# Gate to layer 1 of a convolution chain: chunks of 5, 5 and 4 row pairs, other PSUM banks, early clearing of the sums, pointwise chunks between depthwise ones

### Which function is being tuned?

```python
# layer 0, after the window attention
t = softmax(conv(x, wt, pad=1), axis=1)                      # 8 gate channels
x = silu(bn(conv(t, wp), gp, bp)) + x                        # gate, 1x1
for dw, ga, ba, pw, gb, bb in ((dw1, ...), (dw2, ...)):
    x = silu(bn(conv(x, dw, pad=1, groups=32), ga, ba))      # depthwise 3x3
    x = silu(bn(conv(x, pw), gb, bb))                        # pointwise 1x1
# layer 1
for _ in range(3):
    t = relu(conv3x3(x, w1) + b1)
    x = x + (1/3) * (conv3x3(t, w2) + b2)
x = relu(x)
```

### What does the change do?

The gate's chunks of 7, 4 and 3 pairs become 5, 5 and 4, and those of the four following stages follow suit. The output projection (line 748) and its two VectorE additions use the same list. In the gate matmuls the loop over column parity q becomes the outer one. The PSUM banks are given out anew: the sums of layer 1 are in banks 0 and 1, its hidden maps in 2 and 3, and the stages before use 2 to 7. The two clearing matmuls move into the stretch of idle matmuls before depthwise 1, of which 8 are left of 12. The first pointwise chunk no longer waits for the preparation; the third one waits for its reads of PSUM. Depthwise 2 and pointwise chunks alternate on TensorE, with ScalarE in the same order. VectorE clears the border rows of the hidden map before the end of the preparation. The tile of the pairs is 256 elements longer.

```diff
@@ -61,18 +61,19 @@
 HPAIRS = PAIRS + 1
 
 
-GATE_CHUNKS = [(0, 7), (7, 4), (11, 3)]
-DW_CHUNKS = [(0, 7), (7, 4), (11, 4)]
-HID_CHUNKS = [(0, 6), (6, 4), (10, 4)]
-X_CHUNKS = [(0, 6), (6, 4), (10, 5)]
+GATE_CHUNKS = [(0, 5), (5, 5), (10, 4)]
+DW_CHUNKS = [(0, 5), (5, 5), (10, 5)]
+HID_CHUNKS = [(0, 4), (4, 5), (9, 5)]
+X_CHUNKS = [(0, 4), (4, 5), (9, 6)]
 X_SPLIT = [8, 7, 6, 5]
 H_SPLIT = [8, 7, 6]
 L1_CHUNK = len(GATE_CHUNKS)
 X_FIRST = 2
 
 
-WO_BANKS, WP_BANKS, DW1_BANKS, DW2_BANKS = [6, 7], [4, 5, 3], [1, 0, 6], [7, 6, 4]
-PW1_BANKS, PW2_BANKS = [4, 0, 2], [0, 6, 4]
+WO_BANKS, WP_BANKS, DW1_BANKS, DW2_BANKS = [6, 7], [4, 5, 3], [6, 7, 3], [4, 5, 4]
+PW1_BANKS, PW2_BANKS = [4, 6, 2], [6, 2, 4]
+SUM_BANKS, L1_BANKS = [0, 1], [2, 3]
 
 C1_FIRST, C1_EDGE = X_SPLIT[STEPS] - 1, 4
 C1_MID = CROWS - C1_FIRST - C1_EDGE
@@ -272,7 +273,7 @@
         wv_sb, xwin = wv_x[:, 0:MID], wv_x[:, MID:]
         xp = sb("x_parity", [128, NPIX])
         G = sb("qk_product", [128, 128])
-        arena = sb("keys_and_wv_then_pairs", [128, QUARTERS * NWIN * KVW + 256])
+        arena = sb("keys_and_wv_then_pairs", [128, QUARTERS * NWIN * KVW + 512])
         kvz = arena[:, 0:QUARTERS * NWIN * KVW].rearrange("p (b w c) -> p b w c", b=QUARTERS, w=NWIN)
         sx = sb("scores", [128, GROUPS, SLOTS, 64])
         srow = sb("score_rows", [128, GROUPS, 3, SLOTS])
@@ -763,8 +764,8 @@
             pe.wait_ge(S["gt_ev"], 1)
             wp = W["wp"].rearrange("p (b m) -> p b m", b=QUARTERS)
             for k, (first, n) in enumerate(GATE_CHUNKS):
-                for h, b, r, at in quarter_parts(first, n):
-                    for q in range(2):
+                for q in range(2):
+                    for h, b, r, at in quarter_parts(first, n):
                         for p in range(2):
                             to, o = 64 * h + 32 * p, 32 * (2 * p + q)
                             out = psum[to:to + 32, WP_BANKS[k], SIDE * at:SIDE * (at + r.stop - r.start)]
@@ -784,13 +785,13 @@
                                               start=(x == 0 and not onto_seed), stop=(x == 2), skip_group_check=True)
                 return mm
 
-            def turned(src, pack, h, pieces, bk, onto_zero=False):
+            def turned(src, pack, h, pieces, bk):
 
                 for own, at, pair, n in pieces:
                     to = MAIN[h] if own == "main" else NEXT[h]
                     q = MAIN[h]
                     mm = nc.tensor.matmul(psum[to, bk, SIDE * at:SIDE * (at + n)], pack[q, q], src[q, in_chunk(pair, n)],
-                                          start=not onto_zero, stop=True, skip_group_check=True)
+                                          start=True, stop=True, skip_group_check=True)
                 return mm
 
             def x_wait(chunk):
@@ -812,7 +813,10 @@
                     pe.wait_ge(S["x_dve"], chunk - L1_CHUNK - 1)
 
 
-            idle(12, 0)
+            idle(8, 0)
+            for bk in SUM_BANKS:
+                nc.tensor.matmul(psum[:, bk, :], zeros[:, 0:128], zeros[:, 0:1].to_broadcast([128, 512]),
+                                 start=True, stop=True, skip_group_check=True)
             pe.wait_ge(S["in_dw1"], 16)
             def depthwise1(k):
                 x_wait(k)
@@ -824,7 +828,7 @@
                 pe.wait_ge(S["dw1_act"], k + 1)
                 for h in range(2):
                     pieces = tile_pieces(h, *HID_CHUNKS[k], PAIRS, DW_CHUNKS, HPAIRS, (h, 1 - h))
-                    mm = turned(dw_map, W["pw1"], h, pieces, PW1_BANKS[k] + h, onto_zero=(k == 2))
+                    mm = turned(dw_map, W["pw1"], h, pieces, PW1_BANKS[k] + h)
                 mm.then_inc(S["pw1_mm"], 1)
 
             def depthwise2(k):
@@ -841,34 +845,33 @@
 
             depthwise1(0)
             depthwise1(1)
-            pe.wait_ge(S["prep_done"], 1)
             pointwise1(0)
             depthwise1(2)
-            for bk in (2, 3):
-                nc.tensor.matmul(psum[:, bk, :], zeros[:, 0:128], zeros[:, 0:1].to_broadcast([128, 512]),
-                                 start=True, stop=True, skip_group_check=True)
             pointwise1(1)
-            pointwise1(2)
             pe.wait_ge(S["in_dw2"], 16)
             pe.wait_ge(S["hid_pad"], 1)
-            for k in range(3):
-                depthwise2(k)
-            for k in range(3):
-                pointwise2(k)
+            depthwise2(0)
+            pe.wait_ge(S["prep_sb"], 7)
+            pointwise1(2)
+            depthwise2(1)
+            pointwise2(0)
+            depthwise2(2)
+            pointwise2(1)
+            pointwise2(2)
 
 
             for step in range(STEPS):
                 pe.wait_ge(S["in_w1"], 16)
                 for k, (first, n) in enumerate(two_chunks(H_SPLIT[step], HPAIRS)):
                     x_wait(L1_CHUNK + 2 * step + k)
-                    conv_pairs(X, XPAIRS, W["w1"], first, n, k).then_inc(S["l1_c1"], 1)
+                    conv_pairs(X, XPAIRS, W["w1"], first, n, L1_BANKS[k]).then_inc(S["l1_c1"], 1)
                 pe.wait_ge(S["in_w2"], 16)
                 for k, (first, n) in enumerate(two_chunks(X_SPLIT[step + 1], PAIRS)):
                     pe.wait_ge(S["hid_act"], len(HID_CHUNKS) + 2 * step + k + 1)
                     pe.wait_ge(S["hid_dve"], 2 * step + k + 1)
                     pe.wait_ge(S["seed_act"], 2 * step + k + 1)
                     pe.wait_ge(S["seed_dve"], 2 * step + k + 1)
-                    conv_pairs(HID, PAIRS, W["w2"], first, n, 2 + k, onto_seed=True).then_inc(S["l1_c2"], 1)
+                    conv_pairs(HID, PAIRS, W["w2"], first, n, SUM_BANKS[k], onto_seed=True).then_inc(S["l1_c2"], 1)
 
 
 
@@ -1320,6 +1323,10 @@
             nc.vector.tensor_copy(V2[0:96, 10:11], psum[0:96, 2, 3:4]).then_inc(S["prep_sb"], 1)
             nc.vector.tensor_copy(V2[:, 8:10], psum[:, 2, 1:3]).then_inc(S["prep_sb"], 1)
             nc.vector.tensor_tensor(V2[:, 7:8], psum[:, 2, 0:1], vcol("d3b"), ALU.add).then_inc(S["prep_sb"], 1)
+            dve.wait_ge(S["hid_act"], 1)
+            for h in range(2):
+                op = nc.vector.memset(HID[h][96 * h:96 * h + 32, (PAIRS - 1) * h, 1:1 + SIDE], 0.0)
+            op.then_inc(S["hid_pad"], 1)
             dve.wait_ge(S["prep_sb"], 7)
             nc.vector.tensor_scalar(sel_kb[:, :], W["sel"][:, 96:128], V2[:, 9:10], None, ALU.mult
                                     ).then_inc(S["prep_done"], 1)
@@ -1330,10 +1337,6 @@
             nc.vector.tensor_copy(identb[:, :], ident[:, :]).then_inc(S["identb"], 1)
 
 
-            dve.wait_ge(S["hid_act"], 1)
-            for h in range(2):
-                op = nc.vector.memset(HID[h][96 * h:96 * h + 32, (PAIRS - 1) * h, 1:1 + SIDE], 0.0)
-            op.then_inc(S["hid_pad"], 1)
             dve.wait_ge(S["x_main"], 2 * L1_CHUNK + 1)
             for h in range(2):
                 op = nc.vector.memset(X[h][MAIN[h], (XPAIRS - 1) * h, 1:1 + SIDE], 0.0)
...
@@ -1357,7 +1360,7 @@
                 for k, (first, n) in enumerate(two_chunks(H_SPLIT[step], HPAIRS)):
                     dve.wait_ge(S["l1_c1"], 2 * step + k + 1)
                     for kind in (0, 1, 2) if k == 0 else (0, 1):
-                        dst, src, bias = hidden(1, kind, first, n, psum[:, k, 0:n * SIDE])
+                        dst, src, bias = hidden(1, kind, first, n, psum[:, L1_BANKS[k], 0:n * SIDE])
                         op = nc.vector.tensor_scalar(dst, src, bias, 0.0, ALU.add, ALU.max)
                     op.then_inc(S["hid_dve"], 1)
                     if k == 0 and step > 0:
...
@@ -1698,11 +1701,13 @@
             hidden_out(0)
             depthwise1_out(2)
             hidden_out(1)
+            depthwise2_out(0)
             hidden_out(2)
-            for k in range(3):
-                depthwise2_out(k)
-            for k in range(3):
-                x_out(k)
+            depthwise2_out(1)
+            x_out(0)
+            depthwise2_out(2)
+            x_out(1)
+            x_out(2)
 
             def seed(step, m, first, n):
 
...
```

More of the change, by code:

```diff
@@ L1347, in seed @@
                     dve.wait_ge(S["x_dve"], 2 * step)
-                dst, src, bias = seeded(1, first, n, 2 + m)
+                dst, src, bias = seeded(1, first, n, SUM_BANKS[m])
                 nc.vector.tensor_scalar(dst, src, float(STEPS), bias, ALU.mult, ALU.add).then_inc(S["seed_dve"], 1)
@@ L1369, in _ @@
                     dve.wait_ge(S["l1_c2"], 2 * step + k + 1)
-                    moves = [new_x(1, next_row, first, n, 2 + k) for next_row in (False, True)]
+                    moves = [new_x(1, next_row, first, n, SUM_BANKS[k]) for next_row in (False, True)]
                     if k == 1:
-                        moves.append(edge_x(0, n, 2 + k))
+                        moves.append(edge_x(0, n, SUM_BANKS[k]))
                     for dst, src in moves:
@@ L1712, in seed @@
                     act.wait_ge(S["x_act"], 2 * step)
-                dst, src, bias = seeded(0, first, n, 2 + m)
```

(7 more changed lines are left out.)

### Where does the old version spend its time?

The page is one execution under the profiler, slowest core; times in us unless marked ns, Lnnn a source line. Parts: engine busy times, 40 slices in busy tenths (PEclk is TensorE's granted clock), DMA queues, the critical chain, the costliest instruction groups (busy, mean ns, idle before and its releaser), DMA issues.

```text
span 138.2 us, 3813 instructions; the slowest of 8 cores (137.1 to 138.2 us)
## 1 busy us (share of the span) xinstructions
PE 125.8 (91%) x1618; PEld 74.9 (54%) x1619; DVE 88.0 (64%) x215; ACT 72.4 (52%) x151; POOL 32.6 (24%) x50
## 2 busy tenths in 40 slices
PE   6995698998989899999999989999898999899981
PEld 4753576666546544445444967474357665245530
DVE  6579923175830066785884454795895974997972
ACT  4757950066655659784884034452211842976500
POOL 8819800000000000000000886200295005403000
PEclk9999999999999999999999999999999999999998
DMA  3794400006128000000000000000000000224001
GB/s 117 143 292 189 112 5 5 0 5 174 59 31 331 3 0 0 0 0 5 0 0 5 0 5 0 5 0 0 0 5 0 2 5 0 50 71 121 0 5 58
DMA packets 3840, 6.23 MB, mean 45 GB/s; under 512 B 752, under 2 KB 2608, under 8 KB 3824
## 3 DMA queue, kind: packets, MB, share of 16 engines
q1 hardware_dynamic: 3600, 5.58, 14.0%
q0 software_dynamic: 192, 0.40, 1.1%
q10 hardware_dynamic: 32, 0.01, 0.1%
HBM read 4.98 MB, written 0.20 MB: 38 GB/s over the span
## 4 chain that ended last, share of the span: by engine, by line
PE 76%; DVE 14%; ACT 4%; issue 3%; DVEq 0%; ACTq 0%
PE psum L782 22%; PE psum L1049 8%; PE psum L601 5%; PE psum L589 4%; PE psum L934 3%; PE psum L1005 3%; PE psum L883 2%; PE psum L717 2%; PE psum L595 2%; DVE keys_and_wv_then_pairs L1306 2%; PE psum L1141 2%; PE psum L1094 2%; PE psum L916 2%; PE psum L1034 2%; PE psum L792 2%
## 5 line engine op out<-in xcount | busy, mean ns | idle before, releaser
L782 PE MATMUL psum<-keys_and_wv_then_pairs,w_w 128*64 128x392 f32 (+4 forms) x144 | 25.5, 506 | 1.2 <-ACT keys_and_wv_then_pairs L1677 0.9
L534 POOL TENSOR_SCALAR map_c<-keys_and_wv_then_pairs,vectors 32x392 f32<-32x392 f32 (+1 forms) x8 | 6.7, 838 | 60.2 <-DVE keys_and_wv_then_pairs L1375 59.6
L782 PEld LDWEIGHTS psum<-keys_and_wv_then_pairs,w_w 128*64 128x64 f32 x144 | 11.7, 136 | 14.6 <-issue 11.6
L601 PE MATMUL psum<-idle_zeros 128*128 128x256 bf16 x80 | 13.8, 299 | 1.0 <-DVE table_warmer L1206 1.0
L1049 PE MATMUL psum<-reached,act_tables 128*32 128x392 f16 (+2 forms) x288 | 12.7, 306 | 0.5 <-DVE reached L1510 0.4
L1361 DVE TENSOR_SCALAR keys_and_wv_then_pairs<-psum,vectors 64x392 f32<-64x392 f32 (+5 forms) x15 | 8.2, 548 | 2.5 <-PE psum L782 2.4
L1049 PEld LDWEIGHTS psum<-reached,act_tables 128*32 128x32 f16 x288 | 6.5, 96 | 5.8 <-DVE reached L1510 2.3
L601 PEld LDWEIGHTS psum<-idle_zeros 128*128 128x128 bf16 x80 | 7.4, 107 | 3.9 <-issue 1.6
L782 PE MATMUL psum<-keys_and_wv_then_pairs,w_dw 128*64 128x224 f32 (+2 forms) x72 | 8.9, 395 | 0.5 <-DVE keys_and_wv_then_pairs L1310 0.5
L1724 ACT ACTIVATE keys_and_wv_then_pairs<-psum,vectors 64x392 f32<-64x392 f32 (+5 forms) x15 | 7.7, 516 | 3.1 <-PE psum L782 2.9
L1738 ACT ACTIVATE keys_and_wv_then_pairs<-psum 64x392 f32<-64x392 f32 (+5 forms) x15 | 6.5, 434 | 4.6 <-PE psum L782 4.4
(11 more groups left out here) (213 smaller groups left out, 248.0 us busy)
## 6 DMA issues: line engine op xcount, KB each, us to landing
w_l<-pack_l SPq DMA_DIRECT2D x1, 768.0 KB, 5.0
w_dw<-pack_dw SPq DMA_DIRECT2D x2, 256.0 KB, 5.4
w_gate<-pack_gate SPq DMA_DIRECT2D x1, 464.0 KB, 8.0
x_parity<-xp SPq DMA_DIRECT2D x1, 392.0 KB, 5.4
near_products<-xq SPq DMA_DIRECT2D x1, 392.0 KB, 7.2
weighted<-argument SPq DMA_DIRECT2D x4, 98.0 KB, 2.9
weighted<-argument POOLq DMA_DIRECT2D x4, 98.0 KB, 3.0
w_w<-pack_w SPq DMA_DIRECT2D x2, 192.0 KB, 3.2
```

Of the source, the lines that this page charges most:

```text
L534: nc.gpsimd.tensor_scalar(inner(PC, r0, nr)[at:at + 32], src[:, first:first + nr, 1 + q:1 + q + SIDE - 1:2], V[lanes, VCOL["vb"]:VCOL["vb" ...
L601: nc.tensor.matmul(psum[:, bk, 0:IDLE], zeros[:, 0:128], zeros[:, :], start=True, stop=True)
L782: mm = nc.tensor.matmul(psum[MAIN[h], bk, 0:n * SIDE], w[:, x, h, :], maps[h][:, span(h, first, n, entries), x:x + SIDE], start=(x == 0 an ...
```

### What were the times without the change?

| | |
|---|---|
| time, median of 3 (lowest to highest) | 141.05 us (140.96 to 141.09) |
| the profiled execution: its time, its span on the slowest core | 140.44 us, 138.2 us |
| spans of the 8 cores | 137.1 to 138.2 us |
| granted TensorE clock, by core | 0.996 to 1.0 |
| PE busy, PEld, DVE, ACT, POOL (share of the span) | 91%, 54%, 64%, 52%, 24% |
| chain that ended last, by engine | PE 76%, DVE 14%, ACT 4%, issue 3% |
| its largest line, the matmuls of `conv_pairs` (L782) | 22% |

### What was predicted before the run?

TensorE was taken as the bound between gate and layer 1 and nearly gapless after. Layer 1 starting some 2.05 us earlier, less 0.15 for split projections, gave 1.9 us less: 139.15 us, between 138.6 and 140.2.

### What happened to the run time?

New time over old: 0.9864, so faster.

The changed kernel takes 139.31 us (median of four, 138.81 to 139.77) where the one before took 141.07 (140.96 to 141.27): ratio 0.9864, 95% interval 0.9837 to 0.9891, or 1.76 us less. The profiled execution took 138.81 us, with spans of 135.6 to 136.5 us.

A forecast was written before the change was run, and what follows sets the result against it.

The forecast's parts named there:

- one wait: TensorE's wait for VectorE's preparation chain before the first pointwise chunk: predicted to go, taking off 0.82 us.
- The bound: TensorE, nearly gapless from layer 1 to 76 us: an earlier start of layer 1 should move the end one for one.
- The start of depthwise 1: First gate chunk of 5 pairs; gate, idle and clearing matmuls then set the start, around 34.0 us: about 0.35 us off.
- The estimate of 0.15 us for the split projections: Loss of 0.15 us since chunk 5 to 10 crosses quarters and gate and output projections get a third more, shorter matmuls.
- Depthwise 1 to layer 1: From 34.0 us, 29 depthwise and 23 pointwise pairs take about 11.7 us, ending at 45.7; SiLU and handovers end at 46.6.
- The ScalarE price: Ahead of layer 1: SiLU of 5 pairs (mean 0.75 us) and its handovers, from 45.7 to 46.6 us.
- Interleaving, named as what hides the SiLUs: Between depthwise 1 and layer 1: every other SiLU gets a depthwise chunk of 1.2 to 1.5 us to hide under.
- The feared exposure of SiLUs at each pointwise chunk: Rival: 0.6 us at three or four hand-overs, plus 0.5 for split projections, ending at 141.5; slower by over 0.2%: chance 0.05.

### Why was the prediction right, and which of its steps were off?

**The main cause.** The change takes 1.84 us out of the stretch between the gate and layer 1 on every core (17.84 to 16.00 us), and 1.76 us off the time (141.07 to 139.31, ratio 0.9864, interval 0.9837 to 0.9891). The largest part is one wait: TensorE no longer waits for VectorE's preparation before the first pointwise chunk. Moving that wait alone in the kernel before took 0.91 us out of the stretch; putting it back into the changed kernel added 1.45. The second is the size of the chunks, 0.55 us, all of it in an earlier start of depthwise 1. The prediction named both and gave 139.15 us.

**The number came closer than the steps.** The prediction added up 0.35 us for the start, 1.7 for depthwise 1 to layer 1, and took off 0.15: 1.9. Measured were 0.60, 1.24 and nothing: 1.84. The errors cancel, and that the forecast lies within 0.16 us of the time is in part luck. There is also a slip in its arithmetic. It put 29 depthwise pairs at 0.30 us and 23 pointwise pairs at 0.11 down as 11.7 us, but at these rates they are 11.2. Its own rates would have given some 0.5 us more gain, a time of about 138.65 us; the slip made up for half of what the rates left out.

**The bound was read rightly.** Step: TensorE sets the pace, and behind the start of layer 1 an earlier start moves the end one for one. From layer 1 to layer 2 it is 25.68 us before and 25.67 after, and from there to the last write 60.72 in both. The new banks of layer 1 changed nothing. TensorE took its matmuls in program order. In the kernel before, VectorE's last copy of rows for depthwise 1's last chunk ended at 36.86 us, but that chunk began only at 39.25, behind the pointwise chunk and its wait:

```profile
36.47 0.39 DVE L1297 COPY keys_and_wv_then_pairs<-keys_and_wv_then_pairs 64x56 f32<-64x56 f32 x2
...
39.25 1.36 PE L782 MATMUL psum<-keys_and_wv_then_pairs,w_dw 128*64 128x224 f32 x12
```

The Trainium skill, "TensorE: Matmul & The Clock Gate", section "Step-by-step: what each phase is for", has the rule: matmuls stay in program order, and only weight loads are pulled ahead. The trace agrees as to the matmuls.

**The start of depthwise 1: 0.35 us predicted, 0.60 measured.** The step was right in kind: with 5 pairs the data come early enough, and the idle and clearing matmuls then set the start. It was mis-sized because the end of these was put at 34.0 us. With the old sizes put back, the start went to 3.50 us and a wait of 0.54 us for VectorE returned. The remaining 0.03 us of the gain stayed when the old sizes were put back.

**The estimate of 0.15 us for the split projections: nothing.** From output projection to gate it is 2.65 us before and 2.66 after, and the output projection's matmuls take 1.53 us in 24 records and in 32. The gate matmuls take 1.55 us in 64 records against 1.57 in 48; with the old sizes and the new order of the loops they took 1.54. So the split costs 0.01 us and the order of the loops gives 0.03 back.

**Depthwise 1 to layer 1: 1.7 us predicted, 1.24 measured.** This step missed. The sum took depthwise at 0.30 us a pair from a row in which three chunks follow each other, and pointwise at 0.11 from another such row. In pieces they cost more. By starts in the timeline of the changed kernel the 29 depthwise pairs took 8.99 us, against 8.7 by that rate, and the 23 pointwise pairs 3.09 against 2.5; a pointwise chunk of 5 pairs between depthwise chunks takes 0.65 us, or 0.13 a pair. So the matmuls up to the last SiLUs took 12.1 us (33.33 to 45.41), not 11.7. The ScalarE price was nearly right: the prediction allowed 0.9 us from there to layer 1, and it was 0.99, with 0.82 for the SiLU of 5 pairs in both halves. The SiLU rows of 224, 280 and 392 columns are 0.54, 0.58 and 0.68 us, 0.83 ns a column over a fixed part of some 0.35 us. The Trainium skill, "ScalarE: Activation LUTs", section "What ACT_TABLE_LOAD costs", gives 0.833 ns an element and 186 ns, with about 93 more for each pointer operand; with the two that these SiLUs have, that is an estimate of 0.56, 0.61 and 0.70 us. The rows lie within 0.03 of it.

**Interleaving, named as what hides the SiLUs: next to nothing.** With the changed kernel put back into stage order (all of pointwise 1, all of depthwise 2, all of pointwise 2), the stretch became 0.15 us shorter (15.85), and with the old sizes interleaving gained 0.18 (16.73 to 16.55). It does hide SiLUs: a wait for ScalarE ahead of layer 1 goes (0.61 us with the new sizes, in stage order), and so does 0.20 us at the last pointwise 1 chunk. But it has the 14 pairs of depthwise 2 in three pieces, 4.43 us against 4.12 in one run, and its last output chunk comes later, so that from the output chunks to layer 1 it is 0.05 us more in spite of the wait that went. The feared exposure of SiLUs at each pointwise chunk did not come: between depthwise 1 and layer 1 TensorE stops for 0.04 us and, just ahead of layer 1, for 0.14.

**The parts depend on each other.** One path through the runs, with what each step takes off the stretch:

| kernel | gate to layer 1, us | step |
|---|---|---|
| before | 17.84 | |
| wait moved | 16.93 | 0.91 |
| also clearing early, banks | 16.73 | 0.20 |
| also interleaved | 16.55 | 0.18 |
| also chunks of 5, 5, 4 (the change) | 16.00 | 0.55 |

Taken out of the changed kernel one at a time, the same parts are worth 1.45 (wait), 0.54 (clearing), -0.15 (interleaving) and 0.55 (sizes), 2.39 in all, not 1.84. The wait costs more in the changed kernel because TensorE gets there earlier and VectorE hardly does. Without the wait TensorE reaches the first pointwise chunk 5.93 us after the first gate matmul, against 6.79 in the kernel before with the wait moved: 0.60 us by the earlier start, and 0.27 because the first two depthwise chunks hold 10 pairs and not 11. With the wait it starts that chunk at 7.39 us, against 7.68 before, only 0.29 sooner.

The clearing costs more once nothing waits where it stood. In the changed kernel it costs its full 0.54 us. In stage order with the old sizes it hid the SiLU of depthwise 1's last chunk: with the clearing moved away a wait of 0.17 us showed there, and the two pointwise chunks took 1.36 us instead of 0.99. This is also why the step of 0.20 us in the table is no price of the clearing alone; the new banks are in it too, and no run has them alone.

The sizes depend on the order too: they are worth 0.55 us interleaved and 0.88 in stage order (16.73 to 15.85), where they also shorten the wait ahead of layer 1 from 0.89 to 0.61 us. The change without its interleaving is the shorter of the two, by the stretch; by the times (139.58 and 139.31) the two are not told apart.

What stays open: why the matmuls at the two ends of a depthwise piece take longer. The 0.31 us are measured, the reason is not.

### What carries over to other kernels?

Look for waits of the pacing engine that protect more than the next instruction needs: here a wait for a whole side computation, where only a read of one PSUM bank had to be over, cost 0.91 us, and would have eaten more than half of what the rest of the change gave (0.39 us with the wait, 0.93 without). Take the rate of a matmul from rows with the grouping that it will have, since 0.29 us a pair back to back (4.12 for 14) was 0.32 in pieces; and price a part of a change in both surroundings, as moving the clearing was worth 0.20 us in one and 0.54 in the other.

Compare stretches inside one core, from one landmark instruction to the next: the one used here repeats within 0.03 us over the eight cores of an execution, where their whole spans differ by 1.1 us (137.1 to 138.2 before) and the times of fifteen executions of the kernel before ran from 140.56 to 141.96.

### What was not expected of the hardware?

Cutting a run of depthwise matmuls (weights 128 x 64) by pointwise chunks (64 x 64) costs TensorE about 0.15 us for each further piece: 14 pairs took 4.43 us in three pieces and 4.12 in one, with the granted clock at 1.00 in both stretches. Inside a chunk of 5 pairs the matmuls follow each other every 0.24 us in both orders; a piece has 0.28 us at its first step and 0.33 at its last, where the run goes on with 0.24. The one run also holds the starts of its second and third chunk, and they cost nothing extra (0.18 and 0.23 us to the next step), so what costs is the border to the pointwise matmuls. Why it does is not shown.

Cutting the gate matmuls into a third more slices of the same columns in all was nearly free: 64 records of up to 140 columns took 1.55 us and 48 of up to 196 took 1.54, both with the loop over column parity outside; with that loop inside, 48 took 1.57.
